# Linear attention stage: per-head denominators, scales applied in the rectification, gains folded into rotary tables, four batches in an unrolled staggered schedule

### What is the reference?

```python
qkv = x @ Wqkv.T + bqkv
q, k, v = jnp.split(qkv, 3, axis=-1)
q = rmsnorm(q, gq)        # x * rsqrt(mean(x*x) + eps) * g
k = rmsnorm(k, gk)
...
q = apply_rope(q, cos, sin)   # (r cos - i sin, r sin + i cos) on neighbouring channels
k = apply_rope(k, cos, sin)
qf = jax.nn.relu(q)
kf = jax.nn.relu(k)
vpad = jnp.concatenate([v, jnp.ones_like(v[..., :1])], axis=-1)
vk = jnp.einsum('bhlp,bhld->bhpd', vpad, kf)
res = jnp.einsum('bhpd,bhld->bhlp', vk, qf)
attn = res[..., :-1] / (res[..., -1:] + EPS_LIN)
attn = attn.transpose(0, 2, 1, 3).reshape(B, L, D)
out = rmsnorm(attn @ Wout.T + bout, gout)
```

### Which lines change?

The denominators of a head are computed once per head: the second operand of L1108 shrinks from 256 to 144 columns, and the add and the reciprocal act on 16 numbers per token in place of 128; the quotient reads them with a broadcast. The scaling of q and k (L1213) goes; its gain is multiplied once into four rotary tables, and its root mean square is the scale of the rectification, now eight instructions of 128 columns on ScalarE. The rectification then waits for the root, the rotation no longer does. Both means move from VectorE to GpSimd. The bias adds take all four tiles of a batch in one instruction each, and wait for all four projections. The copy of x on ScalarE (L1139) goes. Some buffers become double, the order of the loads changes, and the loop becomes straight code in which the last scaling of a batch comes one step later in VectorE's list than its output projection. Deleted lines of more than three in a row are left out below; they stand in the kernel above.

```diff
-        x_now = buf("x_now", [P, N])
-        qk, v = buf("qk", [P, T, 2, D]), buf("v", [P, T, D + 1])
-        squares, qk_rms, out_rms = buf("squares", [P, 2, D]), buf("qk_rms", [P, 2 * T]), buf("out_rms", [P, T])
+        table = [buf(f"table{i}", [P, T, 2, PAIRS]) for i in range(4)]
+        qk, v = buf("qk", [P, T, 2, D]), buf("v", [P, 2, T, D + 1])
+        squares, qk_rms, out_rms = buf("squares", [P, 2, 2, D]), buf("qk_rms", [P, 2, 2 * T]), buf("out_rms", [P, 2, T])
         turned = buf("turned", [P, T, 2, D])
         product = [buf(f"product{i}", [P, T, 2, PAIRS]) for i in range(4)]
         feature, feature_t = buf("feature", [P, T, 2, D]), buf("feature_t", [P, T, P])
...
+        vk, k_sum = buf("vk", [P, D + HEADS]), buf("k_sum", [P, 1])
+        inverse, attn, attn_t = buf("inverse", [P, T, HEADS]), buf("attn", [P, T, D]), buf("attn_t", [P, T, P])
+        projected = buf("projected", [P, 2, T, D])
+        qkv, t_bank, vk_bank, res, out_bank = (
+            core.psum[:, 0:4, :], core.banks[4], core.banks[5],
+            core.psum[:, 6:8, 0:2 * (D + HEADS)].rearrange("p a (t c) -> p a t c", t=2), core.banks[5])
...
-                def front(b):
+                def qk_root(b):
+                    pool.wait_ge(squares_ready, 2 * T * (b + 1))
+                    rms = qk_rms[:, b % 2, :]
+                    nc.gpsimd.tensor_scalar(rms, rms, 1.0 / D, EPS_RMS, ALU.mult, ALU.add).then_inc(mean_ready, 1)
                     pool.wait_ge(mean_ready, b + 1)
-                    nc.gpsimd.tensor_tensor(qk_rms[:], qk_rms[:], power[:], ALU.pow).then_inc(rms_ready, 1)
-                def back(b):
+                    nc.gpsimd.tensor_tensor(rms, rms, power[:], ALU.pow).then_inc(rms_ready, 1)
+                def out_root(b):
+                    pool.wait_ge(out_squares, T * (b + 1))
+                    rms = out_rms[:, b % 2, :]
+                    nc.gpsimd.tensor_scalar(rms, rms, 1.0 / D, EPS_RMS, ALU.mult, ALU.add).then_inc(out_mean, 1)
                     pool.wait_ge(out_mean, b + 1)
...
+                    nc.gpsimd.tensor_tensor(rms, rms, power[:, 0:T], ALU.pow).then_inc(out_rms_ready, 1)
+                for at in range(B + 2):
+                    if inside(at):
+                        qk_root(at)
+                    if inside(at - 1):
+                        out_root(at - 1)
...
                 def project(b):
-                    pe.wait_ge(x_ready, b + 1)
-                    at_least(pe, v_ready, b * T)
+                    at_least(pe, qk_ready, b)
+                    at_least(pe, v_ready, b)
                     for t in range(T):
-                        nc.tensor.matmul(qkv_banks[t][:, 0:3 * D], x_now[:, bass.ts(t, P)], w_qkv[:]
-                                         ).then_inc(qkv_ready, 1)
+                        tick = nc.tensor.matmul(qkv[:, t, 0:3 * D], core.xn_chan[:, bass.ts(b * T + t, P)], w_qkv[:])
+                    tick.then_inc(qkv_ready, 1)
...
+                    at_least(pe, attn_ready, b)
                     for t in range(T):
-                        tick = nc.tensor.matmul(res_banks[t // 2][:, bass.ts(t % 2, 2 * D)], feature_t[:, t, :],
-                                                vk[:].rearrange("p a d -> p (a d)"))
+                        tick = nc.tensor.matmul(res[:, t // 2, t % 2, :], feature_t[:, t, :], vk[:])
                     tick.then_inc(res_ready, 1)
-                    pe.wait_ge(attn_ready, b * 2 + 2)
+                def project_out(b):
+                    pe.wait_ge(attn_ready, b + 1)
...
                 pe.wait_ge(first_loaded, 16 * FIRST)
                 pe.wait_ge(constants_ready, 2)
-                turns(pe, project, turn, back)
+                project(0)
+                for at in range(B + 1):
+                    if inside(at - 1):
+                        sum_keys(at - 1)
+                    if inside(at + 1):
+                        project(at + 1)
+                    if inside(at - 1):
+                        attend(at - 1)
+                        if at == 1:
+                            pe.wait_ge(loaded, 16 * (len(loads) - FIRST))
+                        project_out(at - 1)
             @block.scalar
             def _(act):
...
                 def square_qk(b):
...
+                    act.wait_ge(qk_ready, b + 1)
+                    for i in range(2 * T):
+                        if i >= 2 or b:
+                            act.wait_ge(squares_ready, 2 * T * b + i - 1)
+                        nc.scalar.activation(squares[:, 0, i % 2, :], qk[:, i // 2, i % 2, :], ACT.Square,
+                                             accum_out=qk_rms[:, b % 2, i:i + 1]).then_inc(squares_ready, 1)
                 def relu(b):
-                    act.wait_ge(turned_ready, b * 2 + 2)
+                    act.wait_ge(turned_ready, 2 * (b + 1))
+                    act.wait_ge(rms_ready, b + 1)
                     at_least(act, ft_ready, b)
-                    nc.scalar.activation(feature[:], turned[:], ACT.Relu).then_inc(feature_ready, 1)
+                    for which in (1, 0):
+                        for t in range(T):
+                            i = 2 * t + which
+                            tick = nc.scalar.activation(feature[:, t, which, :], turned[:, t, which, :], ACT.Relu,
+                                                        scale=qk_rms[:, b % 2, i:i + 1])
+                        tick.then_inc(feature_ready, 1)
...
+                        if t >= 2 or b:
+                            act.wait_ge(out_squares, b * T + t - 1)
+                        nc.scalar.activation(squares[:, 1, t % 2, :], projected[:, b % 2, t, :], ACT.Square,
+                                             accum_out=out_rms[:, b % 2, t:t + 1]).then_inc(out_squares, 1)
+                for at in range(B + 1):
+                    if inside(at - 1):
+                        copy_ft(at - 1)
+                    if inside(at):
+                        square_qk(at)
+                    if inside(at - 1):
+                        copy_at(at - 1)
+                    if inside(at):
+                        relu(at)
+                    if inside(at - 1):
+                        square_out(at - 1)
...
                 def add_bias(b):
...
+                    dve.wait_ge(qkv_ready, b + 1)
+                    at_least(dve, squares_ready, 2 * T * b)
+                    at_least(dve, products_ready, 4 * b)
+                    nc.vector.tensor_tensor(qk[:].rearrange("p t a d -> p t (a d)"), qkv[:, :, 0:2 * D],
+                                            b_qkv[:, 0:2 * D].unsqueeze(1).broadcast_to([P, T, 2 * D]), ALU.add
+                                            ).then_inc(qk_ready, 1)
+                    at_least(dve, vk_ready, b - 1)
+                    nc.vector.tensor_tensor(v[:, b % 2, :, 0:D], qkv[:, :, 2 * D:3 * D],
+                                            b_qkv[:, 2 * D:3 * D].unsqueeze(1).broadcast_to([P, T, D]), ALU.add
+                                            ).then_inc(v_ready, 1)
                 def rotate(b):
-                    dve.wait_ge(scaled, b + 1)
-                    at_least(dve, feature_ready, b)
+                    dve.wait_ge(qk_ready, b + 1)
+                    at_least(dve, feature_ready, 2 * b)
                     pairs = qk[:].rearrange("p t a (m two) -> p t a m two", two=2)
-                    table = [x[:].unsqueeze(2).broadcast_to([P, T, 2, PAIRS]) for x in (cos, sin)]
-                    for i, (which, tab) in enumerate(((0, 0), (1, 1), (0, 1), (1, 0))):
-                        nc.vector.tensor_tensor(product[i][:], pairs[:, :, :, :, which], table[tab], ALU.mult
+                    for i, which in enumerate((0, 1, 0, 1)):
+                        nc.vector.tensor_tensor(product[i][:], pairs[:, :, :, :, which], table[i][:], ALU.mult
                                                 ).then_inc(products_ready, 1)
...
-                    nc.vector.tensor_scalar(vk[:, 1, :], same_head[:], k_sum[:], None, ALU.mult).then_inc(vk_masked, 1)
+                    nc.vector.tensor_scalar(vk[:, D:D + HEADS], same_head[:, 0:D:D // HEADS], k_sum[:], None, ALU.mult
+                                            ).then_inc(vk_masked, 1)
                 def divide(b):
                     dve.wait_ge(res_ready, b + 1)
...
+                    at_least(dve, at_ready, b)
+                    inv = inverse[:].rearrange("p (a t) h -> p a t h", a=2)
+                    nc.vector.tensor_scalar(inv, res[:, :, :, D:D + HEADS], EPS_DEN, None, ALU.add).then_inc(inverse_step, 1)
+                    dve.wait_ge(inverse_step, 2 * b + 1)
+                    nc.vector.reciprocal(inverse[:], inverse[:]).then_inc(inverse_step, 1)
+                    dve.wait_ge(inverse_step, 2 * b + 2)
+                    for a in range(2):
+                        tick = nc.vector.tensor_tensor(
+                            attn[:, 2 * a:2 * a + 2, :].rearrange("p t (h c) -> p t h c", h=HEADS),
```

(98 more changed lines are left out.)

12 lines of the change are left out of this document (4 added, 8 removed).

### What did one profiled run look like?

One profiled execution on the slowest core, in us unless ns is written; L12 is line 12 of the kernel. 1 busy time (PEld: TensorE's weight loads), 2 busy tenths in 40 slices (PEclk: granted clock), 3 DMA queues, 4 the chain that ended last, 5 costly groups with the idle time before them and its releaser, 6 DMA issues. The chain is left out here.

```text
span 2949.0 us, 45804 instructions
## 1 busy us (share of the span) xinstructions
PE 2477.2 (84%) x14857; PEld 1713.1 (58%) x14857; DVE 1627.7 (55%) x3359; ACT 1226.3 (42%) x3239; POOL 653.6 (22%) x590
## 2 busy tenths in 40 slices
PE   6997996999999969984699654348999999999857
PEld 3554663444544537762377532237888888888744
DVE  2555444555555556652566435546666666666433
ACT  4553223555555535541355312223444444444312
POOL 1001002000000045630555211112222222222200
PEclk9997997999999969996699876569999999999969
DMA  0000000000000000000000000010100000000000
GB/s 24 4 4 11 17 16 4 4 7 4 4 4 4 0 25 1 0 2 13 26 1 0 5 12 15 3 38 3 34 33 33 1 33 32 33 1 33 0 17 14
DMA packets 26511, 37.91 MB, mean 13 GB/s; under 512 B 9720, under 2 KB 19736, under 8 KB 24376
## 3 DMA queue, kind: packets, MB, share of 16 engines
q1 hardware_dynamic: 26424, 36.84, 3.9%
HBM read 34.34 MB, written 1.18 MB: 12 GB/s over the span
## 5 line engine op out<-in xcount | busy, mean ns | idle before, releaser
L668 DVE TENSOR_REDUCE full_neg_max<-psum 128x2 f32<-128x1024 f32 x128 | 156.8, 1225 | 162.5 <-PE psum L507 162.5
L2342 ACT COPY delta_defect<-psum 128x512 f32<-128x512 f32 x160 | 93.9, 587 | 263.3 <-PE psum L2209 263.1
L2209 PE MATMUL psum<-delta_system,delta_inverse 128*128 128x128 f32 x1280 | 176.1, 280 | 16.4 <-DVE delta_inverse L2479 12.9
L2220 PE MATMUL psum<-delta_inverse,delta_defect 128*128 128x128 f32 x1280 | 174.1, 279 | 16.5 <-ACT delta_defect L2342 16.5
L2220 PEld LDWEIGHTS psum<-delta_inverse,delta_defect 128*128 128x128 f32 x1280 | 157.6, 191 | 38.7 <-ACT delta_defect L2342 36.6
L623 ACT ACTIVATE full_probs<-psum,full_neg_max 128x512 f32<-128x512 f32 x256 | 174.7, 692 | 2.4 <-DVE full_neg_max L668 2.4
L2209 PEld LDWEIGHTS psum<-delta_system,delta_inverse 128*128 128x128 f32 x1280 | 155.3, 191 | 30.1 <-DVE delta_inverse L2479 29.6
L2479 DVE SCALAR_TENSOR_TENSOR delta_inverse<-delta_inverse,psum 128x512 f32<-128x512 f32 x160 | 109.1, 682 | 109.5 <-PE psum L2220 109.5
L2437 DVE SCALAR_TENSOR_TENSOR delta_kq<-psum,delta_w_conv,delta_kq 128x511 f32<-128x511 f32 (+2 forms) x192 | 142.9, 745 | 41.7 <-ACT delta_kq L2319 40.5
L521 PEld LDWEIGHTS psum<-identity,full_probs 128*128 128x128 f32 x1024 | 112.2, 140 | 88.4 <-issue 83.8
L467 POOL TENSOR_TENSOR full_coef_wide<-full_inverse,full_ones 128x512 f32<-128x512 f32 x32 | 33.4, 1044 | 518.3 <-DVE full_inverse L646 518.3
(11 more groups left out here) (379 smaller groups left out, 5714.3 us busy)
## 6 DMA issues: line engine op xcount, KB each, us to landing
delta_product<-decay_rows SPq DMA_DIRECT2D x8, 1024.0 KB, 5.7
delta_decay<-decay_rows SPq DMA_DIRECT2D x8, 1024.0 KB, 7.7
experts_w<-in_w_experts SPq DMA_DIRECT2D x8, 384.0 KB, 3.0
full_w_land<-in_w_attn SPq DMA_DIRECT2D x8, 256.0 KB, 2.7
delta_w_in<-in_w_in SPq DMA_DIRECT2D x8, 256.0 KB, 2.5
local_w_qkv<-in_w_qkv_local SPq DMA_DIRECT2D x2, 768.0 KB, 4.2
x_tok<-in_tokens SPq DMA_DIRECT2D x4, 256.0 KB, 2.9
causal_w_land<-in_w_attn SPq DMA_DIRECT2D x4, 256.0 KB, 2.6
```

What stands on the lines that cost most here:

```text
L668: nc.vector.tensor_reduce(neg_max[:, s % STEPS, :], score_banks[s % 2][:, :, 0:width(s)], AX_X, ALU.max, negate=True).then_inc(max_ready, 1)
L2209: tick = nc.tensor.matmul(defect_bank[:, bass.ts(t, P)], x[:, t, :], w[:, t, :])
L2220: tick = nc.tensor.matmul(r_bank[:, bass.ts(t, P)], defect[:, t, :], x[:, t, :])
```

### How long did it take before?

| | before |
|---|---|
| time, median of 3 (lowest to highest) | 2952.54 us (2949.96 to 2954.46) |
| profiled execution, its own time | 2950.75 us |
| span of the profile | 2949.0 us |
| mean granted TensorE clock over the span | 0.903 |
| busy over the span: TensorE matmul / VectorE / ScalarE / GpSimd | 84% / 55% / 42% / 22% |
| the stage: first instruction to first add of the next stage | 1778.8 to 1895.7 us |
| in the stage, 1778.8 to 1895.4 us: matmul / VectorE / ScalarE / GpSimd busy | 47.1 / 64.0 / 30.6 / 12.0 us |

### What was expected?

A loop of dependences through VectorE's long list was taken to bound the stage. Three turns save about 30.5 us, the back about 4.7, the head perhaps 0.5: 36 us, from 2952.5 to 2916.5 us, range 2908 to 2926.

### What happened to the run time?

The edit saved 1.6% of the run time.

| | before | after |
|---|---|---|
| time, median of 4 (lowest to highest) | 2952.82 us (2949.96 to 2954.46) | 2906.52 us (2904.27 to 2908.52) |
| ratio, 95% interval | 1 | 0.9843 [0.983, 0.9855] |
| span of the profile | 2949.0 us | 2902.5 us |
| first instruction of the stage | 1778.79 us | 1778.26 us |
| the stage, to the first add of the next one | 116.95 us | 72.89 us |

The kernel is 46.3 us faster, 1.6%. The spans differ by 46.5 us: 44.06 us lie in the stage, 2.1 us in the stages right behind it, 0.5 us were there before the stage began. A turn is counted from one sum of keys (L1096, now L1097) to the next, the back from the last sum of keys to the first add of the residual stage.

A forecast was written before the change was run, and what follows sets the result against it.

The forecast's parts named there:

- a loop of waits bounds the stage: In this stage engines wait in turn; a loop of dependences through VectorE's long list bounds a turn of 25.20 us.
- let the quotient shrink: On VectorE, each batch's two reciprocals, 3.5 us, shrink to some 0.5 us; the quotient takes 1.5 us of a turn.
- took the scaling off VectorE: In each batch's VectorE list, the scaling, a quarter of 8.7 us, goes altogether.
- let the rotation slip under the projection and the product: On VectorE, the rotation no longer waits for the root and slips under projection and product; no separate size given.
- A head that stays about even: Head of 21.10 us: loses scaling, gains tables (some 2.5 us), whole-batch bias adds, longer rectification; perhaps 0.5 us shorter.
- The way to the other side: Tables and longer rectification keep turns at 25 us, head grows 8 us: 2960 us; little weight, slower by over 0.2% 0.02.
- the size of a turn: Each of the three turns takes 14.5 us in place of 24.7, so about 30.5 us saved.
- TensorE's steps: In a turn: sum and transposes 3 us, projection 3 to 4, product 2, transpose and copy 1.7, output projection 2.1.
- a projection of 3 to 4 us: In the loop of a turn, TensorE's projection was put at 3 to 4 us.
- The rectifications were to run beside the loop: In each turn, the eight rectifications and the root run beside the loop, adding nothing to its 14.5 us.
- The back was forecast to lose 4.7 us: Back, 21.50 us: loses 3.3 us in quotient, about 1.7 of the 3.78 us product, against some 0.3 for the mean.
- The mean on GpSimd: In the back, the mean on GpSimd costs some 0.3 us.

### Why was the prediction right in its mechanism and short in its size?

Main cause. The stage was bound by one loop of waits through VectorE, and the change took two things out of it that are about equal. Denominators once per head, put alone into the kernel before, took the stage from 116.95 to 96.45 us (20.5 us). Starting the rotation ahead of the quotient instead of behind the bias add of the output projection is the other: with that order alone undone in the kernel after, the stage took 93.08 us in place of 72.89 (20.2 us), on the same instructions. What lies between those two kernels is worth the 3.4 us that remain (96.45 to 93.08): the fold of the scaling into the rectification, the projection of each batch one turn earlier, the whole-batch adds, the doubled buffers and the straight code. They were not told apart by runs.

The order pays only where its operand is there in time. The order alone in the kernel before cost 6.8 us, since VectorE then waited for the root until 10.6 us into the turn, scaled, rotated and only then divided. With the scaling back on VectorE in the kernel after, and the rotation behind the quotient, the stage took 85.71 us, 12.8 more than after; even there the root came 0.2 us after the product in the second turn, so that a rotation that waits for it could not have gone ahead of the quotient without delaying it. So the fold is needed for the full gain. How much of the loss in the kernel before is due to the missing fold, and how much to the projection that comes a turn later there, stays open.

Right. The forecast said that a loop of waits bounds the stage and not an engine, and so it is: the same instructions in the other order took 20.2 us more. It let the quotient shrink, took the scaling off VectorE and let the rotation slip under the projection and the product; in the second turn the rotation ended 0.2 us after the product, and the quotient then took 1.6 us, where 1.5 was forecast. A head that stays about even was right in its sum: 21.13 and 21.06 us, where 0.5 us less was forecast, although it now holds a second projection. The way to the other side, tables and longer rectifications that stretch the turns, did not happen: the tables took 2.5 us in a head that lost as much elsewhere.

The step that failed is the size of a turn. It was put at 14.5 us, the same for all three, so 30.5 us saved; the three took 13.20, 10.69 and 12.64 us, 37.4 us saved. Two terms were mis-sized:

- TensorE's steps were priced mostly at what they had cost at its lower clock. In the second turn the granted clock was 0.93, and there the sum and transposes took 1.4 us (forecast 3), the projection 2.6 (3 to 4), the product 1.14 (2), transposes and copy 1.3 (1.7), the output projection 1.33 (2.1): that turn was 3.8 us shorter than forecast. The waits had shrunk, TensorE's busy share of the first two turns rose from 45% and 44% to 72% and 67%, and the granted clock from 0.64 to 0.80 and 0.93. With discarded matmuls put into the remaining waits, turns and back became 4.4 us shorter in all, although there was more to do.
- All three turns were charged with a projection of 3 to 4 us. The third has none: each batch is projected one turn earlier than before, and the first of these projections now lies in the head. The third turn ran wholly at the lower clock (0.50), its steps one and a half to two times as long as in the second, and took 12.64 us all the same.

One overlap was smaller than forecast. The rectifications were to run beside the loop; eight of them take 2.44 us and begin only behind the copy of the transposed quotient, so in the first two turns they ended 0.4 and 0.2 us after the output projection was taken out, and the next sum of keys waited for them.

The back was forecast to lose 4.7 us and lost 6.5. Its product ran at the upper level (1.25 us, where 3.78 less 1.7 was forecast). TensorE's wait for the quotient fell from 5.34 to 1.69 us, 3.65 less and not 3.3. The four squares of the output with their sums took 1.3 us (before, 1.7); there two scratch buffers let one start before the other's sum is read. The mean on GpSimd cost 0.1 us and not 0.3.

A further 2.1 us came behind the stage, where the forecast had nothing: from the residual add to the first matmul of the delta stage 89.76 us became 87.65. The token mix there has the same instructions, but the median of its first group of matmuls (the middle of the three numbers, ns) fell, as between the two clock levels; before and after:

```profile
L1346 PE MATMUL psum<-mix_w_r,mix_x_r x32: 273/421/422, 1918.9 to 1934.8; 128*128 128x128 f32 x32
L1325 PE MATMUL psum<-mix_w_r,mix_x_r x32: 272/275/422, 1874.1 to 1888.5; 128*128 128x128 f32 x32
```

That the clock is the whole of it is not shown: over the whole stretch the mean granted clock was 0.58 in both, and with the denominators per channel again the median stood at 417 ns and the stretch took 88.6 us all the same. In the other kernels run here it took 87.8 to 88.6 us, and 90.2 in the slower one. Together 6.9, 1.8 and 2.1 us, less 0.4 in the head, come on top of the parts forecast (35.7 us) and make 46.1; the 46.5 us between the spans also hold 0.5 us from ahead of the stage and 0.2 the other way behind, which is spread.

The Trainium skill, "TensorE: Matmul & The Clock Gate", part 1, says that the throttled state is the default and that activity releases it. By that rule, the trace agrees in the first two turns: the change removed waits, and the clock rose. It fell to 0.50 in the third turn, behind the two busiest, and stood at 0.78 there with discarded matmuls in the waits; so such a gain is not steady.

### What carries over to other kernels?

In a stage where every engine waits in turn, write the loop of waits down step by step, with one count for each turn: here the last turn lacked the projection. A reordering is worth trying only once the operand that it waits for is off its way; here moving a row scale behind a linear step (rotation) and into the rectification, with the projection a turn earlier, did that, and without both the same order lost 6.8 us. When waits of TensorE shrink, price its steps at both clock levels: here they ran at the lower one in one turn and mostly at the upper in another.

### What did the runs show of the hardware?

- The reciprocal on VectorE costs by the number: 1753 ns for 256 numbers, 553 ns for 64, which is (1753 - 553) / 192 = 6.25 ns each, where a product of two tensors of 512 numbers took 685 ns in all. Broadcasting a denominator costs nothing that shows: the quotient of 256 columns took 420 ns with the broadcast and 425 without.
- An activation of 128 columns took 297 ns with a constant scale and 389 ns with its scale read from a column. The Trainium skill, "ScalarE: Activation LUTs", section "What ACT_TABLE_LOAD costs", gives 186 ns and 0.833 ns a column, and 93 ns more for each operand that is a pointer; that makes 293 and 386 ns, and the trace agrees. Eight of them took 2.44 us, where one of 1024 columns had taken 1.06.
- With one scratch buffer the squares came every 0.44 us, with two every 0.30 us, where an instruction waits for the one two places ahead of it and no longer for the one just before it.
